# The expert results of layer 0: stored as they lie, gathered through an index

## The edit

In layer 0, SyncE stores each block's results in the order of the blocks (`y_list`) with a plain DMA. The address per result goes, and with it the two columns that tell token and expert in the scattered rows of layer 0. After the routing is known, VectorE works out anew, for each group of tiles, at which row of `y_list` each token's two results lie (`turns` once, `places` eight times). GpSimd then gathers a tile's results with two indirect DMAs, in place of the one plain load by ScalarE or SyncE. Twelve tiles are combined among the experts and twenty in layer 1's attention. The semaphores are shared out anew, and layer 1's experts store and load as before, their loads all on ScalarE.

```diff
@@ -90,7 +90,7 @@
 FILL_STEPS = (9, 7)
 TABLE_STEPS = (10, 7)
 
-AMONG = (16, GS * FIRST_GROUPS[1])
+AMONG = (12, GS * FIRST_GROUPS[1])
 LAST = GS * ROUTED[1] - AMONG[1]
 DENSE = GS * ROUTED[1]
 DENSE_LATE = 6
...
@@ -184,6 +184,12 @@
         if u == NSEQ - 1:
             step += [("fetch", i) for i in range(AHEAD)]
         yield step
+
+
+def gathered_at(b):
+
+    n = b - AMONG[0]
+    return n if n < GS else GS + 3 * (n - GS) // 2
 
 
 def attention1_steps(tasks):
...
@@ -211,11 +217,8 @@
             step.append(("project", (u - 5) // 2))
         if u < U1:
             step.append(("exp1", u))
-        later = NSEQ - AMONG[0]
-        if u % 2 and u // 2 < later:
-            step.append(("load", 0, AMONG[0] + u // 2))
-        if u % 2 == 0 and 0 <= u // 2 - 2 < later:
-            step.append(("combine", 0, AMONG[0] + u // 2 - 2))
+        step += [("load", 0, b) for b in range(AMONG[0], NSEQ) if gathered_at(b) == u]
+        step += [("combine", 0, b) for b in range(AMONG[0], NSEQ) if gathered_at(b) + 3 == u]
         step += tasks.get(u, [])
         if u < U1:
 
...
@@ -267,7 +270,7 @@
     put(4, ("q_load", 1))
     for g in range(2, NG):
         u = 2 * GS * (g - 2)
-        put(u + 1, ("norm", NG + g))
+        put(u + (1 if g > 2 else 3), ("norm", NG + g))
         put(u + (2 if g > 2 else 4), ("normalize", NG + g))
         put(u + (4 if g > 2 else 6), ("k1", g))
         put(u + 7, ("xt", NG + g))
...
@@ -303,13 +306,15 @@
     dense_at = {16 + (n_blocks - 14) * n // len(dense): t for n, t in enumerate(dense)}
     spread_at = {n_blocks - 12 + 2 * n: ("spread", m) for n, m in enumerate(ON_PE if layer == 1 else ())}
     late = [t for u in sorted(tasks) if u >= begun for t in tasks[u]]
+    if layer == 0:
+        late += [("turns",)] + [("places", g) for g in range(NG)]
     tails = [t for t in late if t[0] == "tail"]
     late = [t for t in late if t not in tails]
     rest = False
     fetched = AHEAD
     loads, combines = {}, {}
     for b in range(AMONG[layer]):
-        begins = FIRST_DONE[layer] + 6 + (4 * b // 3 if layer == 0 else 11 * b // 10)
+        begins = FIRST_DONE[layer] + 6 + (8 * b // 5 if layer == 0 else 11 * b // 10)
         loads.setdefault(begins, []).append(("load", layer, b))
         combines.setdefault(begins + 3, []).append(("combine", layer, b))
     begin_after = max(combines) - len(after)
...
@@ -456,7 +461,8 @@
 
     x_rows = [nc.dram_tensor(f"x_rows{k}", [SLOTS, ROW], F32, kind="Internal").ap() for k in (0, 1)]
     empty_rows = nc.dram_tensor("empty_rows", [NO_TOKEN * P, ROW], F32, kind="Internal").ap()
-    y_rows = [nc.dram_tensor(f"y_rows{k}", [(2 * NSEQ + NO_TOKEN) * P, D], F32, kind="Internal").ap() for k in (0, 1)]
+    y_list = nc.dram_tensor("y_list", [BLOCKS[0] * P, D], F32, kind="Internal").ap()
+    y_rows = nc.dram_tensor("y_rows", [(2 * NSEQ + NO_TOKEN) * P, D], F32, kind="Internal").ap()
 
 
     v_rows = nc.dram_tensor("v_rows", [NSEQ, UNIT_ROWS, D], F32, kind="Internal").ap()
...
@@ -731,10 +742,18 @@
 
             return 16 * len(range(slot, max(n, 0), ring))
 
+        def listed(slot, n):
+
+            return landed(slot, min(n, BLOCKS[0]), YR)
+
+        def stored(slot, n):
+
+            return max(landed(slot, n, YR) - landed(slot, BLOCKS[0], YR), 0)
+
         def expert_register(eng, w, i):
 
             _, k, s = of_block(i)
-            w.wait_ge("expert_of", k + 1)
+            w.wait_ge("table_of", 2 * k + 1)
             return nc.s_assert_within(eng.value_load(expert_of[0:1, k, s:s + 1]), 0, (NEXP - 1) * TWOH0,
                                       skip_runtime_bounds_check_because="the table is made of these")
 
...
@@ -846,6 +865,10 @@
                         w.wait_ge("pv", NSEQ + layer * U1)
                     r = row_register(row_of[0:1, k, s:s + 1], SLOTS - P)
                     sync.dma_start(x_in(i), x_rows[layer][bass.ds(r, P), :]).then_inc(sem(f"x_in{i % XR}"), 16)
+                elif t[0] == "store" and t[1] < BLOCKS[0]:
+                    i = t[1]
+                    w.wait_ge("y_sb", i + 1)
+                    sync.dma_start(y_list[i * P:(i + 1) * P, :], y_sb[:, i % YR, :]).then_inc(sem(f"rows{i % YR}"), 16)
                 elif t[0] == "rest" and t[1] in ("k1", "q1"):
                     g = t[2]
                     w.wait_ge("split_lo", place[t[1:]] + 1)
...
@@ -878,20 +901,13 @@
                         for n, part in enumerate(Q_PARTS):
                             src = q_rows[g % 2][part].rearrange("(a r) n -> r a n", a=HEAD_SETS)
                             sync.dma_start(q_stack[g % 2][n * ROW1:(n + 1) * ROW1, :, :], src).then_inc(sem("q_stack"), 16)
-                elif t[0] == "load" and t[2] >= AMONG[t[1]]:
-                    layer, b = t[1:]
-                    c = layer * NSEQ + b
-                    for r in range(YR):
-                        w.wait_ge(f"y_out{r}", landed(r, blocks_of_tile(layer, b), YR))
-                    w.wait_ge("combined", c - GR + 1)
-                    sync.dma_start(gathered[:, c % GR, :, :], results(layer, b, 1).rearrange("p j n d -> p (j n) d")).then_inc(sem(f"gathered{c % GR}"), 16)
                 elif t[0] == "load_last":
                     q = t[1]
                     for r in range(YR):
-                        w.wait_ge(f"y_out{r}", landed(r, ALL_BLOCKS, YR))
+                        w.wait_ge(f"y_out{r}", stored(r, ALL_BLOCKS))
                     w.wait_ge("split_mm", len(splits))
                     w.wait_ge("v1_mm", NG)
-                    sync.dma_start(last_in[:, 2 * q:2 * q + 2, :, :], results(1, AMONG[1] + 2 * q, 2)).then_inc(sem(f"in_x{q}"), 16)
+                    sync.dma_start(last_in[:, 2 * q:2 * q + 2, :, :], results(AMONG[1] + 2 * q, 2)).then_inc(sem(f"rows{q}"), 16)
                 elif t[0] == "combine" and t[1] == 1:
                     b = t[2]
                     w.wait_ge("combined", NSEQ + b + 1)
...
@@ -1386,13 +1401,13 @@
                         w.wait_ge("y_mm", i - HR + 1)
                         act.activation(hidden[:, i % HR, :, :].rearrange("p t n -> p (t n)"), banks[:, UP_BANK[i % 2], 0:HID1], ACT.Gelu).then_inc(sem("hidden"))
 
-                elif kind == "load" and t[2] < AMONG[t[1]]:
+                elif kind == "load" and t[1] == 1:
                     layer, b = t[1:]
                     c = layer * NSEQ + b
                     for r in range(YR):
-                        w.wait_ge(f"y_out{r}", landed(r, blocks_of_tile(layer, b), YR))
+                        w.wait_ge(f"y_out{r}", stored(r, blocks_of_tile(1, b)))
                     w.wait_ge("combined", c - GR + 1)
-                    act.dma_start(gathered[:, c % GR, :, :], results(layer, b, 1).rearrange("p j n d -> p (j n) d")).then_inc(sem(f"gathered{c % GR}"), 16)
+                    act.dma_start(gathered[:, c % GR, :, :], results(b, 1).rearrange("p j n d -> p (j n) d")).then_inc(sem(f"rows{YR + c % GR}"), 16)
                 elif kind == "dense_up":
                     e, half = t[1:]
                     w.wait_ge("dense_up", 2 * e + half + 1)
...
@@ -1566,7 +1581,7 @@
                     dve.tensor_copy(top_idf[:, s, :, :], top_idx[:, s, :, 0:2]).then_inc(sem("top_idx"))
                     w.wait_ge("top_idx", (GS + 1) * (i + 1))
                     w.wait_ge("constants", N_CONSTANTS)
-                    if g < ROUTED[layer]:
+                    if layer == 1 and g < ROUTED[1]:
                         dve.tensor_copy(xm[:, s, :, D], token_at[:, tiles]).then_inc(sem("xm_place"))
                         dve.tensor_copy(xm[:, s, :, D + 1], top_idf[:, s, :, 0]).then_inc(sem("xm_place"))
                     iota3 = iota8[:, :].unsqueeze(1).to_broadcast([P, GS, NEXP])
...
@@ -1709,6 +1726,34 @@
                             w.wait_ge("table_step", step + 8)
                             dve.tensor_tensor(firsts[:, 0:NEXP], region[:, 0:NEXP], done_rows[:, :], ALU.add).then_inc(sem("table_step"))
                             dve.tensor_tensor(prefix[:, 0, begins:begins + NEXP], begun_rows[:, :], done_rows[:, :], ALU.subtract).then_inc(sem("table_step"))
+                elif kind == "turns":
+                    done = float(FIRST_BLOCKS[0] * P)
+                    n = NEXP
+                    w.wait_ge("table_step", TABLE_STEPS[0] + 2)
+                    w.wait_ge("place", 1)
+                    dve.tensor_copy(turn_at[:, 0:n], region[:, 0:n]).then_inc(sem("place"))
+                    dve.tensor_copy(turn_at[:, n:3 * n], firsts[:, 0:2 * n]).then_inc(sem("place"))
+                    dve.tensor_copy(turn_by[:, 0:1], first_base[:, 0:1]).then_inc(sem("place"))
+                    dve.scalar_tensor_tensor(turn_by[:, 1:n], base[:, n:2 * n - 1], -done, first_base[:, 1:n], ALU.add, ALU.subtract).then_inc(sem("place"))
+                    dve.scalar_tensor_tensor(turn_by[:, n:2 * n], first_base[:, :], done, base[:, 0:n], ALU.add, ALU.subtract).then_inc(sem("place"))
```

(89 more changed lines are left out.)

## The computation

```python
x = x + jnp.tanh(g_xattn[0]) * _L0_xattn_ref(_layernorm(x, axis=-1), ctx_1024, ...)
x = x + jnp.tanh(g_ffn[0]) * _L0_ffn_ref(_layernorm(x, axis=-1), ...)
x = x + jnp.tanh(g_xattn[1]) * _L1_xattn_ref(_layernorm(x, axis=-1), ctx_1024, ctx_1024, ...)
x = x + jnp.tanh(g_ffn[1]) * _L1_ffn_ref(_layernorm(x, axis=-1), ...)
...
# layer 0's experts
scores_BSN = jnp.einsum('bsd,nd->bsn', x, Wr) + br
w_BSN = jax.nn.softmax(scores_BSN, axis=-1)
_, idx_BSK = jax.lax.top_k(scores_BSN + biases_N[None, None, :], K)
val_BSK = jnp.take_along_axis(w_BSN, idx_BSK, axis=-1)
val_BSK = val_BSK / jnp.sum(val_BSK, axis=-1, keepdims=True)
h_NM2H = jnp.einsum('md,ndh->nmh', x_MD, Wl1) + bl1[:, None, :]
a_NMH, b_NMH = (h_NM2H[..., :H], h_NM2H[..., H:])
y_NMD = jnp.einsum('nmh,nhd->nmd', jax.nn.silu(a_NMH) * b_NMH, Wl2) + bl2[:, None, :]
y_MD = jnp.einsum('mn,nmd->md', ew_MN, y_NMD)
```

## Where the time went without the edit

| | |
|---|---|
| time, median of 3 runs | 739.32 us (735.56 to 741.14) |
| profiled execution: time, span | 737.9 us, 736.2 us |
| TensorE busy | 628.5 us, 85% |
| VectorE busy | 560.0 us, 76% |
| ScalarE busy | 442.3 us, 60% |
| GpSimd busy | 446.7 us, 61% |
| granted TensorE clock, mean | 0.954 of full speed |

### Its profile

How to read it: one execution, slowest core, us unless ns; L and a number is a source line. 1 busy time by engine, 2 the same in 40 slices (tenths; PEclk the granted TensorE clock), 3 DMA queues, 4 the chain that set the end, 5 groups by cost and what they waited for, 6 DMA issues and landing times.

```text
span 736.2 us, 16522 instructions
## 1 busy us (share of the span) xinstructions
PE 628.5 (85%) x4501; PEld 569.4 (77%) x4501; DVE 560.0 (76%) x1971; ACT 442.3 (60%) x1275; POOL 446.7 (61%) x665
## 2 busy tenths in 40 slices
PE   6879789888976788898769898989979898689997
PEld 5668779787966788798758787888868787579885
DVE  2368588789886688997886889889798796655784
ACT  2377567676753555665656776866766655434462
POOL 4034347678776777886554334766756668766662
PEclk9999999899996999999997999999999999999999
DMA  9445758454442336335453426334244103433565
GB/s 260 133 119 132 186 161 220 132 139 134 130 111 82 98 97 169 94 98 147 129 154 83 112 58 144 100 85 120 87 81 113 39 18 90 133 88 96 143 178 165
DMA packets 127383, 89.48 MB, mean 122 GB/s; under 512 B 30996, under 2 KB 116276, under 8 KB 127260
## 3 DMA queue, kind: packets, MB, share of 16 engines
q1 hardware_dynamic: 110844, 64.93, 34.8%
q0 software_dynamic: 8128, 17.65, 7.3%
q10 hardware_dynamic: 8320, 5.85, 2.9%
HBM read 50.73 MB, written 39.85 MB: 123 GB/s over the span
## 4 chain that ended last, share of the span: by engine, by line
PE 39%; DVE 27%; ACT 13%; issue 8%; SPq 5%; DMA 4%; POOL 2%; DVEq 1%; ACTq 0%; POOLq 0%
PE banks L1171 8%; PE banks L1034 5%; PE banks L1191 4%; DVE row_max L1428 3%; SPq L824 2%; PE banks L914 2%; PE banks L1212 2%; DVE prob L1431 2%; ACT prob L1304 2%; PE banks L1019 2%; DMA v_rows<-vo 2%; PE banks L1001 2%; PE banks L1202 2%; DVE x_res L1767 2%; PE banks L977 2%
## 5 line engine op out<-in xcount | busy, mean ns | idle before, releaser
L1925 POOL DMA_INDIRECT y_rows<-y_sb,result_at x134 | 129.7, 968 | 61.1 <-issue 25.9
L1918 POOL DMA_INDIRECT x_rows<-xm,row x120 | 120.3, 1003 | 33.1 <-issue 28.9
L1171 PE MATMUL banks<-xb,up 128*128 128x128 f32 x820 | 119.7, 284 | 23.4 <-DVE hidden L1743 11.2
L1171 PEld LDWEIGHTS banks<-xb,up 128*128 128x128 f32 x820 | 105.9, 196 | 35.3 <-issue 13.1
L1880 POOL TENSOR_TENSOR v_flat<-v_raw,row_head 104x64 f32<-104x64 f32 (+1 forms) x128 | 55.6, 462 | 73.2 <-ACT v_raw L1345 72.8
L1329 ACT ACTIVATE prob_t<-banks 128x512 f32<-128x512 f32 x192 | 73.3, 440 | 27.2 <-PE banks L1001 27.1
L1034 PE MATMUL banks<-v_flat,prob_t 128*128 128x108 f32 (+2 forms) x640 | 87.2, 285 | 1.8 <-ACT prob_t L1329 1.2
L1034 PEld LDWEIGHTS banks<-v_flat,prob_t 128*128 128x128 f32 (+1 forms) x640 | 80.1, 198 | 9.6 <-ACT prob_t L1329 6.9
L1191 PE MATMUL banks<-down,hidden 128*128 x536 | 83.4, 279 | 1.0 <-DVE y_sb L1760 0.8
L1191 PEld LDWEIGHTS banks<-down,hidden 128*128 128x128 f32 x536 | 71.7, 194 | 1.7 <-issue 1.5
L1846 POOL TENSOR_TENSOR prob<-prob,inv_sum 128x616 f32<-128x616 f32 x32 | 39.1, 1222 | 55.5 <-DVE inv_sum L1491 55.3
(11 more groups left out here) (238 smaller groups left out, 1630.9 us busy)
## 6 DMA issues: line engine op xcount, KB each, us to landing
vo_flat<-v_rows SPq DMA_DIRECT2D x32, 256.0 KB
x_norm<-x_rows SPq DMA_DIRECT2D x74, 72.0 KB, 2.0
v_rows<-vo SPq DMA_DIRECT2D x38, 128.0 KB
x_far<-x_rows SPq DMA_DIRECT2D x60, 72.0 KB
gathered<-y_rows ACTq DMA_DIRECT2D x32, 128.0 KB
q_rows<-up_raw SPq DMA_DIRECT2D x8, 512.0 KB
q_even<-q_rows SPq DMA_DIRECT2D x12, 256.0 KB
q_odd<-q_rows SPq DMA_DIRECT2D x12, 256.0 KB
```

The costliest lines, as they stand in the source:

```text
L1171: done = pe.matmul(banks[:, UP_BANK[i % 2], part * P:(part + 1) * P], block_w[:, i % WR, part // 2, part % 2 * P:(part % 2 + 1) * P], xb[: ...
L1918: pool.indirect_dma_start(out=x_rows[layer][:, :], out_offset=bass.IndirectOffsetOnAxis(ap=row[:, n, c:c + 1], axis=0), in_=xm[:, i % 2, j ...
L1925: pool.indirect_dma_start(out=y_rows[layer][:, :], out_offset=bass.IndirectOffsetOnAxis(ap=result_at[:, i % (2 * YR):i % (2 * YR) + 1], ax ...
```

## Timing with the edit

Change in run time: +2.4%.

The change made the kernel slower: 755.03 us (median of 10 runs, 752.28 to 758.21) against 737.92 us (10 runs, 735.30 to 741.14), a ratio of 1.0238 with a 95% interval of 1.0212 to 1.0264. The forecast was 732 us.

What follows compares the result with a forecast made beforehand. VectorE was taken to set the pace from 300 to 320 us. Gains of 3.6 + 4 us for waits and 2 us for VectorE, less about 2.5 us for gathers, gave 7 us off 739: 732 us, range 723 to 742 us.

Steps and rivals of the forecast that it cites:

- don't queue behind GpSimd's clears and scatters: Layer 0's experts: stores issued by SyncE avoid GpSimd's queue, so most of the 3.6 us and 4 us waits should go.
- The 7 us credited for waits: Gain entered as 3.6 + 4 us: VectorE's wait for a store at 289.8 us, and first tile loads at 336.6 to 341.2 us.
- The other 4 us: At 336.6 to 341.2 us GpSimd's queue and last store's landing delay first tile loads 1.1 and 2.3 us, plus 0.7 us issue.
- 40 us more where GpSimd is idle more than half the time: Layer 1's attention: 40 gathers add 40 us to GpSimd, which is busy only 16.11 of 38 us there.
- 2.5 us for latency and crowding: Deduction of about 2.5 us from the gain, for the gathers' own latency and crowding in layer 1's attention.
- The strongest way to the other side: Recomputed rows chain five VectorE operations per group; gathers delay values' expansion, half of 40 us uncovered; slower by over 1%: 0.09.
- its sum of 752 us: Slower case with half of the 40 us of gathers uncovered: 739 - 7 + 20 = 752 us.
- The 47 stores taken net out of the experts: Layer 0's experts: GpSimd loses 71 stores of 0.97 us and gets 24 gathers of the same kind, about 47 us less.
- The price of the recomputed rows: VectorE, eight groups: three operations each under 0.42 us and two small copies, some 1.4 us a group, 12 us with preparation.
- the 2 us credited for VectorE's lighter load: VectorE loses 15 us of result addresses and gets 12 us of recomputed rows; 2 of the net 3 us count as gain.
- its 19.35 of 20 us busy: From 300 to 320 us VectorE is busy 19.35 of 20 us, so it sets the pace there.

## Looking back

### Why the prediction was wrong

The measured time is 755.03 us, 2.4% slower than the 737.92 us before, where 732 us was forecast. Some 10.5 us of the loss come in layer 0's experts and 6.0 us in the attention behind them.

**The main cause is SyncE's queue, which had no term in the sum.** The prediction took the stores off GpSimd's queue, said that SyncE's stores "don't queue behind GpSimd's clears and scatters", and put their place in SyncE's queue at nothing without a reason. They queue behind what SyncE already issued. Each store takes 0.42 us there, 30 us for 71, beside the fetch of each block (a register read of 0.27 us and a DMA of 0.34 us) and the attention's keys (0.4 to 0.7 us a DMA, 32 of them). SyncE had about 24 us of waits from 250 to 350 us; with the stores it has 11.4. After 300 us it had 8.1 and has 1.2. Some 29 blocks passed there before, so 12 us of stores met 8.1 us of room (an estimate from 29 times 0.42 us). From 335.8 to 351.3 us the chain of waits of the changed kernel is SyncE issuing without a pause, and VectorE waits 10.0 us for result buffers that SyncE hasn't stored yet. Layer 0's experts end 10.5 us later (394.4 and not 383.9 us). Two runs show it from both sides. The kernel before, with nothing but 71 further 64 KB DMAs on SyncE that nobody waits for, took 751.5 us against 738.9, and its experts ended at 395.4 us, though some 4 us of that are a wait for the attention's first queries that the changed kernel doesn't have. The changed kernel with 32 of SyncE's other DMAs handed to GpSimd took 749.6 us. VectorE's wait for result buffers fell from 10.0 to 0.3 us, and the experts ended at 384.9 us, in another run with the same edit at 388.8: 5.6 to 9.5 of the 10.5 us came back. Handing the 71 stores themselves to GpSimd brought nothing (759.2 us): VectorE then waited 12.7 us for gathers, where it had waited 5.2.

**The 7 us credited for waits were for the most part no waits.** The prediction took from a row of the chain of waits, `289.76 3.63 DMA`, that VectorE waits 3.6 us for a store to free a slot of the ring. The 3.63 us are that store's way from issue to landing. VectorE worked on meanwhile and stood idle for it for 0.35 us there, and for 0.6 us in all from 250 to 380 us (who waited for whom: total, times, longest):

```profile
DVE y_sb L1758 <- DMA y_rows<-y_sb,result_at: 0.6, 2, 0.3
```

The other 4 us, for the first loads of a tile's results at 336.6 to 341.2 us, were a true wait, but TensorE lost 2.0 us by it. It turned into a longer one: the store's landing, a gather of 1.05 us and 2.64 us to its landing, which stops VectorE for 4.5 us and TensorE for 4.9 us. The first combine is at 358.2 us, before at 346.7. From 250 to 300 us TensorE does gain, with 45.65 us of work where it did 43.90; which of the lighter queues gave that, no run shows.

**"40 us more where GpSimd is idle more than half the time", with 2.5 us for latency and crowding, was too small.** The attention is 6.0 us longer, and with its 40 gathers replaced by plain loads the kernel took 747.2 us, 7.9 us less than the changed kernel. The strongest way to the other side that the prediction named, gathers that delay GpSimd's expansion of the values, was right as a mechanism; its size (20 us) was too large. That its sum of 752 us lies near the measured 755 us is luck, as the queue that cost most isn't in it. (The 47 stores taken net out of the experts are 46 us, not 47; nothing hangs on it.) A mean of idle time hides when the engine is needed: gathers stand 1.27 us apart (0.96 us and 0.30 us of issue), and some fall just ahead of the expansion of the values. The chain of waits of the changed kernel, from 493 us (start, duration, what; `v_flat` is the expansion of the values):

```profile
493.42 0.96 POOL gathered L1977
494.38 0.30 issue
494.69 0.17 POOL gathered L1977
494.85 1.08 issue
495.93 1.00 POOL x_rows L1968
496.93 0.30 issue
497.24 1.06 POOL x_rows L1968
498.29 0.01 issue
498.31 1.73 POOL v_flat L1930 x4
500.04 0.09 issue
500.13 2.44 PE banks L1050 x10
```

TensorE waited 6.0 us in all for `v_flat`, which it had never done in this attention before the change, and not at all with the plain loads.

**The price of the recomputed rows was sized well, but VectorE's load didn't set the pace of the changed kernel.** Their three wide operations take 0.36, 0.36 and 0.35 us, as bounded; they cost TensorE about 3 us from 300 to 325 us. But with the rows left out the kernel took 757.9 us against 755.0: as long as SyncE's queue comes behind, they cost nothing that can be measured. Nor did the 2 us credited for VectorE's lighter load come. The prediction read its 19.35 of 20 us busy before the change as a full engine. Much of that was copies held up beside GpSimd's clears: from 300 to 325 us the 14 weight copies took 977 ns each, 13.7 us in all, and from 250 to 275 us, without a clear, 299 ns each (busy time in us, mean in ns):

```profile
L1735 DVE COPY up<-up 128x256 f32 x14 | 13.7, 977 | 0.3
```

What stays open is the rest of about 0.6%: with the 32 DMAs on GpSimd and the attention's gathers replaced by plain loads at once, the kernel took 743.9 us against 738.9 before. The rows and the wait for the first gathers (4.8 us in that trace) are the candidates; no run without them both was made.

### What to carry to other kernels

Before work is moved to another queue, add up what that queue issues already, in the stretch where the work lands, register reads and small DMAs included: its waits (here 24 us in 100, but only 8 in the later 50) are the room, and 0.42 us for each store is the bill. A queue that shows no busy time in the profile can still be the one that paces the stage. And work moved into the idle time of an engine is free only if it doesn't stand right ahead of what the critical engine waits for; look at what follows it in the queue's order, not at the mean. In a chain of waits the time of a DMA is its way to landing; what the waiting engine lost stands in its own idle time, and that is the first measure of what a change there can win back.

### What the hardware showed that was not expected

A short VectorE copy or cast can last until the GpSimd instruction beside it is over. With layer 0's stores on GpSimd a cast of 128x8 elements that else takes 0.16 us took 0.97 us and ended with the 1.14 us clear that GpSimd had begun 0.2 us earlier. The Trainium skill, "SBUF — State Buffer", section "Who interferes with whom", says that copies and casts of VectorE can need a port pair shared with GpSimd, and that whoever comes second waits for the whole instruction. The durations in the traces agree; the ports themselves no run here shows. In the kernel before the weight copies `up` bore such a cost: one took 1.51 us from 308.29 us, and ended 0.15 us after a clear of 1.14 us. From 250 to 385 us they took 476 ns on average, and 332 ns after the change, whose GpSimd clears early and then stands idle (the kernel before, then the changed one):

```profile
L1735 DVE COPY up<-up 128x256 f32 x67 | 31.9, 476 | 4.2 <-PE banks L1171 0.9 <-issue 0.7
```

```profile
L1781 DVE COPY up<-up 128x256 f32 x65 | 21.6, 332 | 10.6 <-issue 5.4 <-PE banks L1187 2.5
```

That is a gain of some 9 us on VectorE (an estimate, 65 x 0.144 us) that the prediction didn't foresee, and that the wait for SyncE swallowed.

A plain 64 KB store costs 0.42 us on SyncE's queue and 0.55 us on GpSimd's, an indirect one of as many rows 0.97 us on GpSimd. The Trainium skill, "DMA: Bandwidth & Descriptors", section "Issuing engine by pattern", gives simple loads and stores to SyncE and indirect ones to GpSimd. The plain store's two durations agree. So does the time: 755.0 us with the plain stores on SyncE, 759.2 us with them on GpSimd. But neither is a gain over the 737.9 us before, and on SyncE the stores fill the queue.
